# Rank rounds between the chunks of a projection, normalisation on VectorE with two store queues, features added by TensorE

## The chip, the cores and the metric

The kernel runs on one core of a Trainium2 chip. Its five engines (TensorE or PE, VectorE or DVE, ScalarE or ACT, GpSimd or POOL, SyncE or SP) run their own instruction streams and meet at semaphores. The metric is the time of one execution on the device in microseconds, lower is better. Times before are the median of 3 runs.

## What is computed

A graph layer over 6250 nodes with 256 features (each of one of 19 types) and 100,000 edges. Cut to what matters:

```
K, Q, V = typed_linear(x, Wk|Wq|Wv, b, node_type)       # a weight matrix per node type
att, v     = edge_msgs(K[src], Q[dst], V[src], e1, e2)  # 4 heads of 56, time features e
att_i, v_i = edge_msgs(K[dst], Q[src], V[dst], e2, e1)  # the same backwards
agg = segment_sum(v * seg_softmax(att), dst) + segment_sum(v_i * seg_softmax(att_i), src)   # plus time sums
o = typed_linear(concat(agg, agg), Wa, ba, node_type)
y = o + x;  yn = (y - mean(y)) / sqrt(var(y) + 1e-5) * gamma[type] + beta[type]
out = layernorm(x + yn)
```

## The kernel before, in words

`gnn_kernel` runs five parts one after the other, each a block that ends when all of its engines and stores are done: `prepare()`, `attend(0)`, `attend(1)`, `normalise()`, `output()`. Between the parts stands a barrier.

**prepare().** Edges and nodes are sorted on the chip. Its last stretch runs two things beside each other. VectorE and TensorE find each edge's place for the backward pass in 200 rounds (`EQ`): in a round, for each of two banks `b`, TensorE adds two bf16 matmuls into `bank[b]` (L555 with the hot vectors of the round before, L558 with the present ones), then VectorE reads out two streams of that bank (L950) and makes the next two hot vectors (L955). So each bank goes to and fro between the engines, and while VectorE has one, TensorE can have the other. In the same TensorE stream the 68 node tiles (`NN`) of 128 nodes are projected: two transposes of the gathered rows (L571), a bias matmul (L578) and one f32 matmul for each of `KC = 2` chunks of 128 features (L581, 479 columns; the trace shows each as two records). `body(it, many)` does four tiles and `many` rounds, 12 rounds in 16 of the 17 bodies and 8 in the last. `rounds(it, r0, r1)` places them by the list `cut`: of a group's three rounds one stands between transposes and bias matmul, two stand behind the projection. The semaphore `projected` releases ScalarE's copy of the row (L626), behind which GpSimd scatters it (L465), and SP's load of the weights of the tile after next (L375).

**attend(0), attend(1)** are the attention forth and back. No line of them is touched.

**normalise().** The sums of the two directions, `acc0` and `acc1` (128 partitions, `NW = 196` windows, 56 columns a head), are multiplied by the inverse of their weights, added, and stored into `agg_table`. It goes in `PARTS = 4` cuts of 49 windows. VectorE scales `acc0` (helper `scale`, L1531) and adds (L1555), GpSimd scales `acc1` (L1531) and adds the time features of 32 partitions (L1563). SP stores each part in four transfers, one a head (L1572), and one for the time columns (L1575). ScalarE issues the load of the output weights `w_out` at the start (L1540).

**output().** For each of the 68 tiles: GpSimd gathers `ax` (sums and features side by side, L1668), TensorE transposes the sums (`turn_sums`, L1699), ScalarE copies them (L1722), TensorE projects them into `y_ps` (`project`: bias L1705, two f32 chunks L1709). VectorE adds the features (L1760), makes features plus beta (L1763), takes statistics (`spread_of`, L1746 and L1749), and after ScalarE's root (L1729) applies the two normalisations (L1753, L1770, L1774, L1780); ScalarE writes the result (L1736), GpSimd scatters it (L1674). `loop` gives each engine a fixed order of stages with lags: VectorE does third (lag 1), second (lag 2), first (lag 3) in each turn, TensorE turns tile i + 5 and projects tile i + 4. `ax` is four deep, `y_ps` and `y` two.

## Time and profile before

| | us |
|---|---|
| median of 3 runs (5047.58 to 5057.99) | 5056.15 |
| the profiled execution | 5058.55 |
| its span, first to last instruction | 5056.5 |
| TensorE busy | 3863.2 (76%) |
| VectorE busy | 4133.7 (82%) |
| ScalarE busy | 2266.0 (45%) |
| GpSimd busy | 3108.1 (61%) |

Times inside a profile are microseconds from the start of the span. A row of the timeline has start, duration, engine, line, operation, output and inputs, how many instructions were merged, and in brackets how long the engine was idle before it and what ended that. SPq is SyncE's queue issuing transfers. Names such as `acc` for the output's tiles come from the memory that they are carved from.

### The profile page before, as it was taken

What the parts mean: (1) busy time and instruction counts of PE and PEld (TensorE: products, weight loads), DVE (VectorE), ACT (ScalarE), POOL (GpSimd) and SP (SyncE); (2) the same over time, 40 slices, a digit from 0 to 9 for tenths busy, and PEclk for the clock granted to TensorE, in tenths of its full rate; (3) what the DMA queues carried; (4) which work ended last, traced back from release to release, by engine and by line L of the source; (5) the groups of instructions that cost most, each with busy time, mean ns of one, the idle gap of its engine ahead of it and who ended that gap; (6) DMA issues with size and microseconds to landing.
All of it is one profiled execution on the core that took longest, in us unless ns stands there. A gap on an engine that the chain in (4) does not pass through costs nothing. (4 is left out here: it accounts for less than half of the span.)

```text
span 5056.5 us, 133234 instructions
## 1 busy us (share of the span) xinstructions
PE 3863.2 (76%) x32600; PEld 2335.1 (46%) x32601; DVE 4133.7 (82%) x13296; ACT 2266.0 (45%) x4671; POOL 3108.1 (61%) x4304
## 2 busy tenths in 40 slices
PE   1357775888878888888888888887688888888276
PEld 1223332554544554545555555554355555555133
DVE  5657774888888888888888888888688888888677
ACT  1101112666666666666666666666422222222133
POOL 4522222777777777777777777777744444444544
PEclk8579987888788888888887888788799999999555
DMA  7643335544444444444444444444355555544554
GB/s 151 186 128 107 111 100 162 152 150 148 150 147 146 148 147 146 147 146 142 146 144 145 142 142 138 141 135 106 102 140 141 140 142 141 140 133 125 141 157 127
DMA packets 494872, 705.14 MB, mean 139 GB/s; under 512 B 154517, under 2 KB 410746, under 8 KB 494689
## 3 DMA queue, kind: packets, MB, share of 16 engines
q0 software_dynamic: 127232, 390.85, 26.1%
q1 hardware_dynamic: 350050, 297.45, 21.1%
q10 hardware_dynamic: 17532, 16.20, 1.0%
q8 instruction: 21, 0.34, 0.0%
q14 instruction: 37, 0.30, 0.0%
HBM read 510.06 MB, written 234.01 MB: 147 GB/s over the span
## 5 line engine op out<-in xcount | busy, mean ns | idle before, releaser
L1158 POOL DMA_INDIRECT kvr<-node_rows,rowb x976 | 1117.3, 1145 | 335.1 <-issue 245.9
L1223 PE MATMUL e_ps<-table,hot_t 128*128 x1952 | 1011.3, 614 | 400.3 <-ACT rowb L1325 364.6
L1168 POOL DMA_INDIRECT back_rows<-rowb x976 | 1064.9, 1091 | 300.7 <-issue 288.6
L1223 PEld LDWEIGHTS e_ps<-table,hot_t 128*128 128x128 f32 x1952 | 360.4, 210 | 884.7 <-issue 884.4
L1325 ACT COPY rowb<-e_ps 128x446 f32<-128x446 f32 x976 | 492.8, 532 | 357.6 <-PE e_ps L1223 356.8
L1246 PEld LDWEIGHTS tp_ps<-less_ident,tops 128*128 128x128 f32 x3904 | 525.1, 201 | 261.2 <-DVE tops L1471 177.0
L1246 PE MATMUL tp_ps<-less_ident,tops 128*128 128x128 f32 x3904 | 564.1, 289 | 104.0 <-DVE tops L1471 103.9
L1238 PE MATMUL tp_ps<-masked,ident 128*128 128x512 f32 x976 | 629.7, 732 | 14.9 <-ACT weight L1318 1.0
L1180 POOL COPY acc<-accq 128x57 f32 x976 | 295.8, 303 | 555.4 <-DVE accq L1508 436.5
L1504 DVE SCALAR_TENSOR_TENSOR accq<-accq,keepf,av_ps 128x57 f32<-128x57 f32 x1952 | 504.8, 259 | 2.8 <-PE av_ps L1262 2.5
L1233 PE MATMUL st_ps<-ident,masked 128*128 128x128 f32 x1952 | 377.9, 325 | 134.0 <-DVE masked L1409 132.2
L1462 DVE TENSOR_REDUCE tmax<-st_ps 128x4 f32<-128x512 f32 x488 | 335.6, 688 | 158.7 <-PE st_ps L1233 158.1
L1508 DVE SCALAR_TENSOR_TENSOR accq<-accq,same,av_ps 32x32 f32<-32x32 f32 x1952 | 446.4, 229 | 0.0
L1262 PE MATMUL av_ps<-rowb,hot_w 128*32 128x32 f32 x3904 | 402.6, 207 | 0.0
L950 DVE CUSTOM_DVE_ANT_0 spare<-bank,hot 125x196 f32<-125x196 f32 x800 | 254.0, 353 | 155.3 <-PE bank L558 145.7
L1262 PEld LDWEIGHTS av_ps<-rowb,hot_w 128*32 128x32 f32 x3904 | 359.6, 124 | 0.0
L1318 ACT ACTIVATE weight<-tp_ps 128x512 f32<-128x512 f32 x488 | 287.1, 588 | 135.1 <-PE tp_ps L1246 135.1
L1306 ACT ACTIVATE far_w<-hot_w,less_big 128x128 f32<-128x128 f32 x488 | 192.1, 394 | 344.6 <-DVE hot_w L1397 344.6
L1233 PEld LDWEIGHTS st_ps<-ident,masked 128*128 128x128 f32 x1952 | 242.0, 160 | 195.8 <-DVE masked L1409 127.5
L1203 PEld LDWEIGHTS r_ps<-mix,rT 8*128 8x128 f32 x1952 | 316.1, 227 | 16.6 <-issue 2.3
L1291 ACT ACT_TABLE_LOAD x242 | 310.5, 1283 | 4.2
L1312 ACT ACT_TABLE_LOAD x242 | 310.5, 1283 | 4.2
(268 smaller groups left out, 7253.4 us busy)
## 6 DMA issues: line engine op xcount, KB each, us to landing
rowb<-back_rows SPq DMA_DIRECT2D x976, 132.5 KB
acc_slots<-accq SPq DMA_DIRECT2D x244, 178.0 KB, 2.4
w<-weights_all SPq DMA_DIRECT2D x68, 479.0 KB
rT<-etime SPq DMA_DIRECT2D x976, 3.5 KB
kvr<-node_rows,rowb POOLq DMA_INDIRECT x976
back_rows<-rowb POOLq DMA_INDIRECT x976
table<-node_rows ACTq DMA_DIRECT2D x2, 5463.5 KB, 31.5
w_both<-in_L_gnn_Wa_dram SPq DMA_DIRECT2D x19, 512.0 KB, 3.9
```

The costliest lines, as they stand in the source:

```text
L1158: nc.gpsimd.indirect_dma_start(kvr[j][:, tile, 0:ROWT], None, node_rows, bass.IndirectOffsetOnAxis(rowb[j][:, tile, ROWB - 1:ROWB].bitcast ...
L1168: nc.gpsimd.indirect_dma_start(back_rows, bass.IndirectOffsetOnAxis(rowb[j][:, tile, ROWB:ROWB + 1].bitcast(I32), 0), rowb[j][:, tile, VOF ...
L1203: mm = nc.tensor.matmul(r_ps[:, t, 0:3 * TD + 3], rT[j][:, t, :], mix[:], start=True, stop=True)
L1223: nc.tensor.matmul(e_ps[tile % 2][:, 0:2 * PART], hot_t[j][:, tile, :], table[:, at(blocks[tile]), :].rearrange("p o k -> p (o k)"), start ...
L1233: mm = nc.tensor.transpose(st_ps[:, t, :], masked[j][:, t, :], ident[:])
L1238: nc.tensor.matmul(tp_ps[:].rearrange("p t e -> p (t e)"), ident[:], masked[j][:].rearrange("p t e -> p (t e)"), start=True, stop=False, s ...
L1246: mm = nc.tensor.matmul(tp_ps[:, t, :], tops[:, now:now + 1].broadcast_to([P, P]), less_ident[:], start=False, stop=True, skip_group_check ...
L1262: mm = nc.tensor.matmul(into[0:WIN, t, HW:AW], hot_w[j][:, t, :], rowb[j][:, t, e0:e0 + TD], start=True, stop=True, skip_group_check=True, ...
L1325: nc.scalar.copy(rowb[j][:, tile, 0:ROWK].rearrange("p (c k) -> p c k", c=2)[:, :, 0:PART], e_ps[tile % 2][:, 0:2 * PART].rearrange("p (c ...
L1462: nc.vector.tensor_reduce(tmax[j][:], st_ps[:], AX.X, ALU.max).then_inc(S["tmax_done"], 1)
L1504: nc.vector.scalar_tensor_tensor(accq[j][:, t, 0:HW], old[:, 0:HW], keepf[j][:, t:t + 1], av[:, t, 0:HW], ALU.mult, ALU.add).then_inc(S["a ...
L1508: nc.vector.scalar_tensor_tensor(accq[j][0:WIN, t, HW:AW], old[0:WIN, HW:AW], same[j][:, t:t + 1], av[0:WIN, t, HW:AW], ALU.mult, ALU.add) ...
```

## The change

Three edits. In `prepare`, the two chunks of a node tile's projection are split: one of the group's rounds now stands between transposes and bias matmul, one between chunk 0 and chunk 1, one behind chunk 1; the cuts are equal thirds of a group. In `normalise`, GpSimd does nothing; VectorE does both scalings, the time sums and the add, in 7 parts of 28 windows; ScalarE's queue stores heads 0 and 1, SP's the time columns and then heads 2 and 3. In `output`, the features are added by a third accumulating f32 matmul with the identity into `y_ps`, L1760 and the tile `y` are gone, L1746 and L1770 read `y_ps`, which is now four banks deep, and TensorE waits for `scaled_made` of the tile four before in place of `y_made`. Two loads of a register (`value_load`) become `load_values`, which has no bounds check.

```diff
--- before.py
+++ after.py
@@ -564,7 +564,7 @@
                     for g in range(4):
                         i = 4 * it + g
                         h = g % 2
-                        cut = [many * g // 4, many * (2 * g + 1) // 8, many * (g + 1) // 4]
+                        cut = [many * (3 * g + c) // 12 for c in range(4)]
                         pe.wait_ge(x_in[g], 16 * it + 16)
                         wait(pe, turned_sb, i - 1)
                         for c in range(KC):
@@ -577,11 +577,12 @@
                         wait(pe, nrow_ready, i - 1)
                         nc.tensor.matmul(nrow_ps[h][:, 0:ROWT], ones_b[0:3, :], bias[h][:],
                                          start=True, stop=False)
-                        for c in range(KC):
-                            mm = nc.tensor.matmul(nrow_ps[h][:, 0:ROWT], xT[h][:, c, :], w[h][:, c, :],
-                                                  start=False, stop=(c == KC - 1))
-                        mm.then_inc(projected, 1)
+                        nc.tensor.matmul(nrow_ps[h][:, 0:ROWT], xT[h][:, 0, :], w[h][:, 0, :],
+                                         start=False, stop=False)
                         rounds(it, cut[1], cut[2])
+                        nc.tensor.matmul(nrow_ps[h][:, 0:ROWT], xT[h][:, 1, :], w[h][:, 1, :],
+                                         start=False, stop=True).then_inc(projected, 1)
+                        rounds(it, cut[2], cut[3])
 
                 body(0, min(RB, EQ))
                 if FULL > 1:
@@ -1524,12 +1525,21 @@
         inverted, scaled_0, scaled_1 = sem("inverted"), sem("scaled_0"), sem("scaled_1")
         time_ready, agg_ready, agg_stored, w_out_in = (sem("time_ready"), sem("agg_ready"), sem("agg_stored"),
                                                        sem("w_out_in"))
-        PARTS = 4
+        PARTS = 7
         cuts = [(NW * b // PARTS, NW * (b + 1) // PARTS) for b in range(PARTS)]
 
         def scale(eng, acc, n, w0, w1):
             return eng.tensor_tensor(acc[:, w0:w1, 0:DK], acc[:, w0:w1, 0:DK],
                                      inv[:, n, w0:w1].unsqueeze(2).broadcast_to([P, w1 - w0, DK]), ALU.mult)
+
+        by_window = agg_table[:, 0:D].rearrange("(w t) c -> t w c", t=WIN)
+
+        def store_heads(eng, b, heads):
+            w0, w1 = cuts[b]
+            eng.wait_ge(agg_ready, b + 1)
+            for h in heads:
+                eng.dma_start(by_window[:, w0:w1, DK * h:DK * h + DK],
+                              acc0[WIN * h:WIN * h + WIN, w0:w1, 0:DK]).then_inc(agg_stored, 16)
 
         with nc.Block() as block:
             @block.scalar
@@ -1539,6 +1549,8 @@
                 for c in range(KC):
                     act.dma_start(w_out[:, c], w_sums[:, c * P:(c + 1) * P, :].rearrange("t k n -> k t n")
                                   ).then_inc(w_out_in, 16)
+                for b in range(PARTS):
+                    store_heads(act, b, (0, 1))
                 act.wait_ge(w_out_in, 16 + 16 * KC)
 
             @block.vector
@@ -1550,29 +1562,20 @@
                 dve.wait_ge(inverted, 3)
                 for b, (w0, w1) in enumerate(cuts):
                     scale(nc.vector, acc0, 0, w0, w1).then_inc(scaled_0, 1)
+                    scale(nc.vector, acc1, 1, w0, w1).then_inc(scaled_1, 1)
+                    nc.vector.tensor_tensor(time1[:, w0:w1, :], time1[:, w0:w1, :], acc0[0:WIN, w0:w1, HW:AW],
+                                            ALU.add).then_inc(time_ready, 1)
                     dve.wait_ge(scaled_0, b + 1)
                     dve.wait_ge(scaled_1, b + 1)
                     nc.vector.tensor_tensor(acc0[:, w0:w1, 0:DK], acc0[:, w0:w1, 0:DK], acc1[:, w0:w1, 0:DK],
                                             ALU.add).then_inc(agg_ready, 1)
 
-            @block.gpsimd
-            def _(pool):
-                pool.wait_ge(inverted, 3)
-                for b, (w0, w1) in enumerate(cuts):
-                    scale(nc.gpsimd, acc1, 1, w0, w1).then_inc(scaled_1, 1)
-                    nc.gpsimd.tensor_tensor(time1[:, w0:w1, :], time1[:, w0:w1, :], acc0[0:WIN, w0:w1, HW:AW],
-                                            ALU.add).then_inc(time_ready, 1)
-
             @block.sync
             def _(sp):
-                by_window = agg_table[:, 0:D].rearrange("(w t) c -> t w c", t=WIN)
                 for b, (w0, w1) in enumerate(cuts):
-                    sp.wait_ge(agg_ready, b + 1)
-                    for h in range(HEADS):
-                        sp.dma_start(by_window[:, w0:w1, DK * h:DK * h + DK],
-                                     acc0[WIN * h:WIN * h + WIN, w0:w1, 0:DK]).then_inc(agg_stored, 16)
                     sp.wait_ge(time_ready, b + 1)
                     sp.dma_start(by_window[:, w0:w1, KW:D], time1[:, w0:w1, :]).then_inc(agg_stored, 16)
+                    store_heads(sp, b, (2, 3))
                 sp.wait_ge(agg_stored, 16 * 5 * PARTS)
         ctx.close()
 
@@ -1601,12 +1604,12 @@
             copies = [sb(f"{name}{n}", shape, dt) for n in range(depth)]
             return [copies[j % depth] for j in range(UO)]
 
-        def banks(name):
-            copies = [ctx.enter_context(nc.psum_tensor(f"{name}{n}", [P, 512], F32)) for n in range(2)]
-            return [copies[j % 2] for j in range(UO)]
+        def banks(depth, name):
+            copies = [ctx.enter_context(nc.psum_tensor(f"{name}{n}", [P, 512], F32)) for n in range(depth)]
+            return [copies[j % depth] for j in range(UO)]
 
         ax, gb, aggT = carve(4, 2 * D), carve(4, 2, D), carve(2, KC, P)
-        y, xb, z, res = carve(2, D), carve(2, D), carve(2, D), carve(4, D)
+        xb, z, res = carve(2, D), carve(2, D), carve(4, D)
         scaled = carve(1, D)[0]
         stats = [several(2, f"stats{n}_", [P, 6], F32) for n in range(2)]
         moments = [several(2, f"moments{n}_", [P, 2], F32) for n in range(2)]
@@ -1615,13 +1618,13 @@
         less_mean = several(2, "less_mean", [P, 1], F32)
         eps = sb("eps", [P, 1], F32)
         ones_3 = sb("ones_3", [3, P], BF16)
-        aggT_ps, y_ps = banks("aggT_ps"), banks("y_ps")
+        aggT_ps, y_ps = banks(2, "aggT_ps"), banks(4, "y_ps")
 
         ax_in = [sem(f"ax_in{j}") for j in range(UO)]
         gb_in = [sem(f"gb_in{j}") for j in range(UO)]
         stored = [sem(f"out_stored{j}") for j in range(UO)]
         set_up, turned, turned_sb, y_mm = sem("set_up"), sem("agg_turned"), sem("agg_turned_sb"), sem("y_mm")
-        y_made, xb_made, scaled_made, z_made = sem("y_made"), sem("xb_made"), sem("scaled_made"), sem("z_made")
+        xb_made, scaled_made, z_made = sem("xb_made"), sem("scaled_made"), sem("z_made")
         stats_made = [sem("stats_made0"), sem("stats_made1")]
         var_ready = [sem("var_ready0"), sem("var_ready1")]
         root_ready = [sem("root_ready0"), sem("root_ready1")]
@@ -1650,7 +1653,7 @@
             @block.sync
             def _(sp):
                 def load_rows(it, j, i):
-                    t = sp.value_load(type_of[0:1, at(i)], min_val=0, max_val=T - 1)
+                    t, = load_values(nc, ENG.SP, type_of[0:1, at(i)], T - 1)
                     wait_apart(sp, passed[0], (z_made, i - UO + 1))
                     for c, b in enumerate((gamma, beta)):
                         sp.dma_start(gb[j][:, c, :], b[at(t), :].rearrange("o n -> (o n)").partition_broadcast(P)
@@ -1664,7 +1667,7 @@
                 nc.gpsimd.memset(ones_3[:], 1.0).then_inc(set_up, 1)
 
                 def gather(it, j, i):
-                    wait_apart(pool, passed[2], (xb_made, i - UO + 1), (y_made, i - UO + 1))
+                    wait_apart(pool, passed[2], (xb_made, i - UO + 1), (y_mm, i - UO + 1))
                     nc.gpsimd.indirect_dma_start(
                         ax[j][:], None, agg_table, bass.IndirectOffsetOnAxis(node_ids_at(i)[:, 1:2], 0)
                     ).then_inc(ax_in[j], 16)
@@ -1691,7 +1694,7 @@
                 types = {}
 
                 def find_type(it, j, i):
-                    types[0] = pe.value_load(type_of[0:1, at(i)], min_val=0, max_val=T - 1)
+                    types[0], = load_values(nc, ENG.PE, type_of[0:1, at(i)], T - 1)
 
                 def turn_sums(it, j, i):
                     wait_apart(pe, passed[3], (ax_in[j], 16 * it + 16), (turned_sb, i - 1))
@@ -1701,15 +1704,16 @@
                     mm.then_inc(turned, 1)
 
                 def project(it, j, i):
-                    wait_apart(pe, passed[3], (turned_sb, i + 1), (y_made, i - 1))
+                    wait_apart(pe, passed[3], (turned_sb, i + 1), (scaled_made, i - UO + 1))
                     nc.tensor.matmul(y_ps[j][:, 0:D], ones_3[:],
                                      bias_out[:, at(types[0]), :].rearrange("p o n -> p (o n)"),
                                      start=True, stop=False)
                     for c in range(KC):
-                        mm = nc.tensor.matmul(y_ps[j][:, 0:D], aggT[j][:, c, :],
-                                              w_out[:, c, at(types[0]), :].rearrange("p o n -> p (o n)"),
-                                              start=False, stop=(c == KC - 1))
-                    mm.then_inc(y_mm, 1)
+                        nc.tensor.matmul(y_ps[j][:, 0:D], aggT[j][:, c, :],
+                                         w_out[:, c, at(types[0]), :].rearrange("p o n -> p (o n)"),
+                                         start=False, stop=False)
+                    nc.tensor.matmul(y_ps[j][:, 0:D], ident[:], ax[j][:, D:2 * D], start=False, stop=True
+                                     ).then_inc(y_mm, 1)
 
                 pe.wait_ge(set_up, 2)
                 loop(pe, [(find_type, 4), (turn_sums, 5), (project, 4)])
@@ -1743,7 +1747,7 @@
             def _(dve):
                 def spread_of(n, a, made, i, j):
                     wait_apart(dve, passed[4], (made, i + 1))
-                    nc.vector.bn_stats(stats[n][j][:], a[j][:]).then_inc(stats_made[n], 1)
+                    nc.vector.bn_stats(stats[n][j][:], a[j][:, 0:D]).then_inc(stats_made[n], 1)
                     wait(dve, inverted[n], i - 1)
                     wait_apart(dve, passed[4], (stats_made[n], i + 1))
                     nc.vector.bn_aggr(moments[n][j][:], stats[n][j][:]).then_inc(var_ready[n], 1)
@@ -1757,17 +1761,15 @@
                     dve.wait_ge(y_mm, i + 1)
                     dve.wait_ge(ax_in[j], 16 * it + 16)
                     wait(dve, z_made, i - 1)
-                    nc.vector.tensor_tensor(y[j][:], y_ps[j][:, 0:D], ax[j][:, D:2 * D], ALU.add
-                                            ).then_inc(y_made, 1)
                     dve.wait_ge(gb_in[j], 32 * it + 32)
                     nc.vector.tensor_tensor(xb[j][:], ax[j][:, D:2 * D], gb[j][:, 1, :], ALU.add
                                             ).then_inc(xb_made, 1)
-                    spread_of(0, y, y_made, i, j)
+                    spread_of(0, y_ps, y_mm, i, j)
 
                 def second(it, j, i):
                     invert(0, i, j)
                     dve.wait_ge(xb_made, i + 1)
-                    nc.vector.scalar_tensor_tensor(scaled[:], y[j][:], moments[0][j][:, 0:1], gb[j][:, 0, :],
+                    nc.vector.scalar_tensor_tensor(scaled[:], y_ps[j][:, 0:D], moments[0][j][:, 0:1], gb[j][:, 0, :],
                                                    ALU.subtract, ALU.mult).then_inc(scaled_made, 1)
                     dve.wait_ge(scaled_made, i + 1)
                     wait(dve, res_ready, i - 1)
```

## Rows read from the trace of the kernel before

**Rows 1.** Windows: stretch, us, busy PE, PEld, DVE, ACT, POOL (instructions), clock, DMA share, GB/s

```profile
294.00:808.00 514.00, 391.43 (x1274) 171.69 (x1274) 385.49 (x2416) 63.28 (x136) 132.49 (x133) 0.91 0.34 106
808.00:4685.00 3877.00, 3195.60 (x30500) 2011.41 (x30500) 3310.84 (x9895) 2074.17 (x4144) 2668.81 (x3927) 0.87 0.49 141
...
4762.00:5056.00 294.00, 199.86 (x476) 105.34 (x476) 220.21 (x748) 98.03 (x273) 136.88 (x138) 0.51 0.49 143
```

**Rows 2.** Waits of the rank stage: total us, times, longest us

```profile
DVE spare L950 <- PE bank L558: 145.7, 70, 28.2
```

**Rows 3.** Timeline around one projection at full clock, rank stage

```profile
486.21 0.33 PE L558 MATMUL bank<-hot,below_bf 125*125 125x392 bf16 x1
...
486.79 0.35 DVE L950 CUSTOM_DVE_ANT_0 spare<-bank,hot 125x196 f32<-125x196 f32 x1
...
487.40 0.37 PE L578 MATMUL nrow_ps<-bias,ones_b 3*128 3x479 bf16 x1
...
487.70 1.88 PE L581 MATMUL nrow_ps<-w,xT 128*128 128x479 f32 x4
...
489.42 0.33 PE L555 MATMUL bank<-hot,rest_bf 125*125 125x392 bf16 x1
...
489.91 0.33 PE L558 MATMUL bank<-hot,below_bf 125*125 125x392 bf16 x1
490.09 0.36 DVE L950 CUSTOM_DVE_ANT_0 spare<-bank,hot 125x196 f32<-125x196 f32 x1 [1.38 <-PE bank L558]
...
491.16 0.38 PE L555 MATMUL bank<-hot,rest_bf 125*125 125x392 bf16 x1 [0.92 <-DVE hot L955]
```

**Rows 4.** Timeline at half clock; groups by line: busy us, mean ns, idle before

```profile
516.12 3.45 PE L581 MATMUL nrow_ps<-w,xT 128*128 128x479 f32 x4
...
L581 PE MATMUL nrow_ps<-w,xT 128*128 128x479 f32 x272 | 154.8, 699 | 0.0
```

**Rows 5.** Timeline of the normalisation

```profile
4688.43 3.02 DVE L1531 TENSOR_TENSOR acc<-acc,inv 128x2744 f32<-128x2744 f32 x1
...
4696.20 18.66 DVE L1555 TENSOR_TENSOR acc<-acc 128x2744 f32<-128x2744 f32 x1 [4.76 <-POOL acc L1531]
...
4740.38 3.02 DVE L1555 TENSOR_TENSOR acc<-acc 128x2744 f32<-128x2744 f32 x1
...
4756.08 2.49 SPq L1575 DMA_DIRECT2D agg_table<-time  x1
4762.61 0.10 POOL L1663 MEMSET eps<- 128x1 f32 x1 [31.12 <-POOLq L1534]
```

**Rows 6.** Windows of the normalisation; DMA queues: packets, MB, share of 16 engines

```profile
4695.00:4700.00 5.00, 0.00 (x0) 0.00 (x0) 3.79 (x1) 0.00 (x0) 5.00 (x3) 0.50 1.10 348
4745.00:4750.00 5.00, 0.00 (x0) 0.00 (x0) 0.00 (x0) 0.00 (x0) 0.00 (x0) 0.50 0.79 151
...
q1 hardware_dynamic: 31728, 6.47, 41.4%
```

**Rows 7.** Timeline of VectorE in the output: first, middle, last tiles

```profile
4777.24 0.48 DVE L1774 SCALAR_TENSOR_TENSOR acc<-acc,inverse 128x256 f32<-128x256 f32 x1
...
4903.49 0.42 DVE L1760 TENSOR_TENSOR acc<-y_ps,acc 128x256 f32<-128x256 f32 x1
4903.83 0.41 DVE L1763 TENSOR_TENSOR acc<-acc 128x256 f32<-128x256 f32 x1
...
5047.75 0.48 DVE L1774 SCALAR_TENSOR_TENSOR acc<-acc,inverse 128x256 f32<-128x256 f32 x1
```

**Rows 8.** TensorE in the output: timeline, start of two tiles; waits

```profile
4771.06 0.66 PE L1699 MATMUL aggT_ps<-ident,acc 128*128 128x128 f32 x2 [1.85 <-DMA acc<-agg_table,node_ids]
...
4773.84 0.63 PE L1699 MATMUL aggT_ps<-ident,acc 128*128 128x128 f32 x2
...
PE aggT_ps L1699 <- DMA acc<-agg_table,node_ids: 61.9, 56, 2.6
```

**Rows 9.** DMA issues of the page: count, KB each, median us to landing

```profile
w_both<-in_L_gnn_Wa_dram SPq DMA_DIRECT2D x19, 512.0 KB, 3.9
```

## The prediction

> **What bounds the kernel now.** I read the trace by stage first, because the three edits lie in three different stages and 77% of the span is touched by none of them. The busy time by stage [rows 1] is to be read with its second column: the last part of the preparation (ranks beside the node projection) takes 514 us with VectorE at 385 and TensorE at 391; attention takes 3877 us and no line of it changes; the output takes 294 us with VectorE at 220 of them and TensorE's granted clock at 0.51, that is at 1.2 GHz nearly throughout. Normalisation is the 77 us between attention and output.
>
> In the rank stage neither engine is full, so the waits come next. VectorE waits 145.7 us for the `bank` matmuls, in 70 waits, the longest 28.2 us [rows 2]. That one is the start of the stage. The other 69 hold 117.5 us, and there are 68 node tiles: about one wait a tile. The timeline shows what it is [rows 3]. In a normal step VectorE takes one pair of banks after the other with no wait; after a tile's projection (L578, L581), which holds TensorE from 487.40 to the next rank matmul at 489.42, VectorE starts 1.38 us late. Right after that TensorE is idle itself: it has caught up both banks and waits 0.92 us for the next hot vectors before 491.16. So the stage loses time to one long interruption while an idle gap stands directly behind it.
>
> In normalisation the timeline [rows 5] shows that VectorE and GpSimd slow each other: the same 2744-element add takes 18.66 us beside GpSimd and 3.02 us alone. The chain is VectorE, then SP's stores, then 4.0 us from the last issue (4756.08 + 2.49 = 4758.57) to the first instruction of the output at 4762.61.
>
> In the output the period of a tile is (5047.75 - 4777.24) / 67 = 4.04 us, L1774 to L1774 [rows 7]. VectorE's own instructions and the latencies between them fill it; TensorE waits for gathered rows in nearly every tile, 61.9 us in 56 waits [rows 8], so it is ahead and not the bound.
>
> **Ranks: the change part by part.** One 479-column f32 chunk is two of the four records of L581. Their 1.88 us and the 2.02 us from the bias matmul to the next rank matmul give 0.40 us a record, so 0.80 us a chunk at the full clock. Moving chunk 1 behind the next round takes 0.80 us out of the break that VectorE waits on: the wait falls from 1.38 to 0.58. Put back one round later it meets the 0.92 us of idle. It needs 0.80 plus up to 0.2 for changing between f32 and bf16 (what 2.02 has over 0.30 for the bias and 1.60), so the next rank matmul is late by 0 to 0.1. VectorE's margin at that point: in the normal step its bank is complete at 486.21 + 0.33, the start follows 0.18 later (489.91 to 490.09 behind the break), thus 486.72, and VectorE is free at 486.79, a margin of 0.07. So the second break costs about 0.06 and the tile wins 0.74.
>
> With TensorE at 1.2 GHz a chunk takes 1.6: L581 takes 3.45 us in such a tile, and the busy time of the line, 154.8 us over 68 tiles against 68 x 1.88 = 127.8, makes 27 / 1.57 = 17 tiles of that kind [rows 4]. There the first break gives 1.6 and the second, over an idle gap of 0.92, takes about 0.75, so 0.85 a tile. Sum: 51 x 0.74 + 17 x 0.85 = 52. The last four tiles have only 8 rounds in the body; the new cuts put no round between their transposes and the bias matmul, so TensorE waits there for ScalarE's copy, some 0.6 us. They lose about 1 us instead of winning 3. **Rank stage: -48 us.** Bounds: if the second break hides nothing but what the first one hides, the gain is only the 0.64 us (2.02 - 1.38) that a break absorbs, less changeover, 28 to 43; if every tile wins its whole chunk, 58.
>
> What moves with it: `projected` comes one round, about 1.9 us, later. Behind it stand ScalarE's copy of the row, GpSimd's scatter, and SP's load of the weights for the tile after next. That load has at least 9 us until its use (two tiles of 6.8 us less the projection's new length of some 4). The nearest transfer, 512 KB from the same queue, lands in 3.9 us [rows 9]. Cover enough; it would cost only beyond 9 us. The end of the stage hangs on VectorE's last round and keeps its 6 us tail.
>
> **Normalisation.** VectorE gets everything: per part three operations of 28 x 56 = 1568 elements and one of 28 x 32 = 896. Alone, 2744 elements take 3.02 us [rows 5], or 1.04 ns an element with 0.16 fixed, of which 0.08 shows between operations that don't depend on each other. 5600 x 1.04 + 4 x 0.08 = 6.14 us a part, 43.0 for seven, from 4688.43 to 4731.4; before, it ended at 4743.4. The stores were behind that: 20 of them, 31,728 packets and 6.47 MB [rows 6]. Now part 1 is ready at 4694.6 and not at 4714.8, and the last part is 896 packets a transfer. Per part 0.92 MB in 6.14 us asks for 150 GB/s, exactly what SP's queue alone gave, 151 GB/s at a DMA share of 0.79 [rows 6]. The w_out load ran at a share of 1.10, so two queues can hold more than one. With two queues each has two transfers of the last part to issue after the last add: SP's last one of 1568 packets took 2.49 us [rows 5], so 896 take 1.4 and two 2.8; with the 4.0 us tail that is 4738.2. I add 1.4 us for what is queued behind w_out on ScalarE's queue: 19 x 256 x 256 floats are 4.98 MB, at 348 GB/s [rows 6] 14.3 us from its issue near 4686, so it is there until about 4700.5. **Normalisation: 4762.6 to 4739.6, -23 us**; bounds -15 (the second rival) and -26.
>
> The Trainium skill ("DMA: Bandwidth & Descriptors", Issuing engines are not separate DMA queues) says that issuing from several engines only saves the sequencer's time, as all run on the same 16 DMA engines. The share of 0.79 in the row leaves a fifth of those engines unused, so here that issue time may be what counts; if the rule holds for the rate too, the result is the second rival's.
>
> **Output.** L1760 goes. From its start to L1763's it held VectorE 0.34 us (4903.49 to 4903.83), its 0.42 us overlapping the next. L1746 and L1770 now read PSUM; L1760 read PSUM and took 0.42 against L1763's 0.41 from SBUF, so 0.01 each [rows 7]. One more wait stands ahead of L1763, at most 0.02. The period falls by 0.30 to 3.74, over 67 tiles 20 us. The first tile comes 0.9 us later, as TensorE adds the features before it. **Output: -19 us.** Bounds -9 and -23. Four `y_ps` banks free TensorE of the wait for VectorE, and it did not wait there before. That SP and TensorE read the type without a bounds check changes only issue time of engines that are ahead: nothing.
>
> The Trainium skill ("VectorE: DVE Perf Modes", The TRN2 errata) gives a PSUM source 120 fixed cycles against 58 from SBUF, 65 ns. By that the two reads would cost 0.13 us a tile, 9 us in all, and the output would win about 11; the row shows 10 ns, and I take the row.
>
> What covers the added matmul is TensorE's lead. At 1.2 GHz its tile is 2.78 us back to back (4771.06 to 4773.84) [rows 8]; L1709's four records take 0.44 to 0.47 each, two more are 0.88 to 0.94, so 3.66 to 3.72 against VectorE's 3.74. The cover is almost used up.
>
> **Sum.** 48 + 23 + 19 = 90 us off the profiled execution's 5058.55 gives 4968.6. That execution lies 2.4 us above the median of the runs shown, so 4966.
>
> **The rivals.** First: the second break stalls VectorE nearly as the first does. For it: a margin of only 0.07 us. Against it: the idle of 0.92 stands in the trace. The ranks then win about 28, total 70: 4986. Second: the stores stay at 151 GB/s whatever the queues, and share the engines with w_out: 6.47 MB / 0.151 = 43 us from the first store at 4693, plus the 7.5 us that w_out still needs: 4743.5, with the tail 4747.5. Normalisation wins 15: 4974. Third: TensorE becomes the bound of the output. If a record costs more than 0.48 us where the next doesn't overlap it (they are shown at up to 0.8), the tile comes near 4.0 and the output wins nothing: 4985. Against it: a busier TensorE may be granted 2.4 GHz, where this vanishes. Fourth, on the other side: the weight load, released a round later, lands after its use. It decides from a landing of 9 us; to eat the 90 us it must take 9 + 90 / 68 = 10.3 us, with the time then 5061 or more, say 5075 at 10.6. Against it: 3.9 us for 512 KB [rows 9], and no wait for `w` among the waits of the stage.
>
> **How the numbers follow.** Forecast 0.49, first rival 0.19, second 0.12, third 0.14, fourth 0.03, and 0.03 for shifts in attention that nothing here foresees. The range takes in each single rival and two of them together: at the top ranks 28, normalisation 16, output 9, that is 53 off, 5003; at the bottom 58 + 26 + 23 = 107, 4949, and a few us for execution spread (5047.6 to 5058.0 before). All but the fourth are faster by far more than 0.2% (10 us), which is about what a measurement can tell from no change; the unforeseen 0.03 is shared out. Faster 0.94, same 0.02, slower 0.04.
>
> **What would show it.** Ranks: the stage some 48 us shorter, about 0.6 us of wait a tile for VectorE in the full-clock tiles behind chunk 0, next to none behind chunk 1. Normalisation: VectorE's four operations a part in 6.1 us without gaps, the DMA share over 0.8. Output: a period of 3.74, L1746 on PSUM at 0.43, TensorE with less than 0.2 us of wait a tile. The prediction is wrong if VectorE waits over 0.3 us behind chunk 1, if stores trail the last add by over 10 us, or if VectorE waits for TensorE in the output.

## The result, and the profile after

The changed kernel takes 4934.99 us (median of 4 runs, 4927.97 to 4945.98) against 5054.82 us (4 runs, 5047.58 to 5057.99): a ratio of 0.9772, with the 95% interval 0.9759 to 0.9784. That is 120 us less. The forecast was 90 us less, 4966, with a range from 4944 to 5003. The direction is right, and the time lies below the range: the prediction of the size was wrong. The profiled execution has a span of 4933.5 us (4935.96 as a time), 123.0 less than the profiled one of before.

Where it went, read from the starts of the first and last instructions of each stage in the two traces:

| stage, us | before | after | difference | forecast |
|---|---|---|---|---|
| start to the first rank round | 295.4 | 299.8 | +4.4 | 0 |
| rank rounds | 511.8 | 425.3 | -86.5 | -48 |
| attention | 3870.7 | 3869.2 | -1.5 | 0 |
| normalisation | 77.4 | 52.9 | -24.5 | -23 |
| output | 293.9 | 279.2 | -14.7 | -19 |

With 0.2 for a barrier between them this is the 123. Two of the three terms are within 5 us; the rank term missed by 38. The table compares two single executions. How much of the 38 belongs to the execution chosen as before is taken up with the experiments. The windows of the changed kernel, in the columns of [rows 1] (stretch, us, busy PE, PEld, DVE, ACT, POOL, clock, DMA share, GB/s):

```profile
298.00:726.00 428.00, 353.63 (x1274) 155.50 (x1274) 383.42 (x2417) 63.20 (x136) 132.03 (x133) 0.99 0.42 127
726.00:4601.00 3875.00, 3202.50 (x30500) 2016.34 (x30500) 3311.31 (x9892) 2073.24 (x4144) 2665.85 (x3927) 0.87 0.49 141
4601.00:4660.00 59.00, 0.00 (x0) 0.00 (x0) 46.02 (x31) 0.00 (x0) 4.18 (x7) 0.50 1.00 203
4660.00:4933.00 273.00, 177.90 (x612) 110.99 (x612) 198.23 (x680) 103.00 (x273) 135.70 (x132) 0.82 0.65 152
```

In the rank stage VectorE's busy time is that of before, 383 us. TensorE's is 38 us smaller with the same 1274 instructions, and its granted clock is 0.99 where it was 0.91. In the output TensorE has 612 instructions where it had 476 and yet is busy for less, 178 against 200 us, with the clock at 0.82 where it was 0.51. The change removes VectorE's work there (220 to 198) as foreseen, and also alters the clock in both stages in which TensorE's stream was edited.

The wait that [rows 2] named, in the changed kernel (total us, times, longest us):

```profile
DVE spare L951 <- PE bank L558: 61.0, 55, 28.8
```

Without the 28.8 of the start, 32.2 us in 54 waits are left of 117.5 in 69. Sorted by size, before: 18 waits over 1.6 us (58.9 us together), 37 of 1.0 to 1.6, one of 0.81, 13 under 0.7. After: none over 1.6, 5 of 1.0 to 1.6, 49 under 0.7.

The timeline around one projection, in the manner of [rows 3] (start, duration, engine, line, operation, in brackets the idle time before it and its cause):

```profile
459.32 0.33 PE L558 MATMUL bank<-hot,below_bf 125*125 125x392 bf16 x1
...
459.58 0.37 PE L578 MATMUL nrow_ps<-bias,ones_b 3*128 3x479 bf16 x1
...
459.88 1.07 PE L580 MATMUL nrow_ps<-w,xT 128*128 128x479 f32 x2
...
460.79 0.33 PE L555 MATMUL bank<-hot,rest_bf 125*125 125x392 bf16 x1
...
461.45 0.97 PE L583 MATMUL nrow_ps<-w,xT 128*128 128x479 f32 x2
461.46 0.36 DVE L951 CUSTOM_DVE_ANT_0 spare<-bank,hot 125x196 f32<-125x196 f32 x1 [0.58 <-PE bank L558]
...
462.75 0.33 PE L558 MATMUL bank<-hot,below_bf 125*125 125x392 bf16 x1
...
463.32 0.36 DVE L951 CUSTOM_DVE_ANT_0 spare<-bank,hot 125x196 f32<-125x196 f32 x1
```

The first break costs VectorE 0.58 us, as worked out. The first rank matmuls behind chunk 1 (L583) end with that of 462.75, and VectorE's read of this bank at 463.32 has no wait ahead of it, as worked out too. What the prediction didn't have is the clock: apart from two chunks at the very start of the stage (at 300.5 and 303.6 us), no chunk runs at the half clock any more.

### The profile page after: what moved, and what is told of

It reads as the page before. It is cut to its first block and busy times, and to the rows that moved or that the text cites. A ratio compares the mean times of both kernels' runs of the same rounds, so it can differ in the third digit from the quotient of the medians.

```text
span 4933.5 us, 133261 instructions
## 1 busy us (share of the span) xinstructions
PE 3809.3 (77%) x32736; PEld 2329.1 (47%) x32737; DVE 4103.2 (83%) x13248; ACT 2270.0 (46%) x4671; POOL 3064.2 (62%) x4296
```

## The experiments

**The three edits one by one.** First the split of the projection alone, in the kernel before:

```diff
-                        cut = [many * g // 4, many * (2 * g + 1) // 8, many * (g + 1) // 4]
+                        cut = [many * (3 * g + c) // 12 for c in range(4)]
...
+                        rounds(it, cut[1], cut[2])
+                        nc.tensor.matmul(nrow_ps[h][:, 0:ROWT], xT[h][:, 1, :], w[h][:, 1, :],
+                                         start=False, stop=True).then_inc(projected, 1)
+                        rounds(it, cut[2], cut[3])
```

> The kernel before with only the split of the projection. The change as a whole took 120 us off; its rank stage lost 86 us in the profile. Theory (granted clock): the split keeps TensorE at its full clock in this stage (0.99 against 0.91), so the split alone gives 80 to 90 us, with about 32 us of waits of VectorE for the bank matmuls beside the start. Rival (break length alone): the clock was an accident of one profile, the split alone gives the forecast 48 us, and the rest came from elsewhere.

Measured: 4976.02 us against 5053.4, ratio 0.9841 (0.982 to 0.9863). The rank stage takes 425.3 us, the same as with all three edits.

```profile
296.00:722.00 426.00, 352.84 (x1272) 154.82 (x1270) 382.88 (x2416) 63.16 (x136) 131.64 (x132) 0.99 0.42 127
```

So nothing of the other two edits is needed for it: the split by itself removes the slow tiles, except for the same two chunks at the start. Over the medians the split wins 77 us (by the interval 69 to 91). The 86.5 us of the table are more, because the rank stage of the execution profiled as before was a long one, as the next two profiles show.

Then normalisation and output alone, each the hunk of the diff for its part:

```diff
-        PARTS = 4
+        PARTS = 7
...
+                for b in range(PARTS):
+                    store_heads(act, b, (0, 1))
```

> The kernel before with only the new normalisation. Theory: the edits are additive, this one gives 24 to 25 us, its stage 53 us in place of 77, and the output behind it starts as slowly as in the changed kernel (some 1 us later after the barrier). Rival: part of it is given back in the output, 15 to 20 us.

```diff
-                    nc.vector.tensor_tensor(y[j][:], y_ps[j][:, 0:D], ax[j][:, D:2 * D], ALU.add
-                                            ).then_inc(y_made, 1)
...
+                    nc.tensor.matmul(y_ps[j][:, 0:D], ident[:], ax[j][:, D:2 * D], start=False, stop=True
+                                     ).then_inc(y_mm, 1)
```

> The kernel before with only the new output. Theory: 14 to 17 us less, a period of 3.78 us a tile, and a granted clock of TensorE near 0.8 in the output in place of 0.51. Rival (VectorE alone sets the period, 3.74): 19 to 20 us less.

Normalisation alone: 5017.98 us, ratio 0.9926 (0.9904 to 0.9949). Its stage takes 52.9 us where it took 77.4, which accounts for 24.5 of the 35 us (26 to 49 by the interval). The rest lies outside its stage: its rank stage, in which no line differs from before, took 495.9 us in this profile, with the clock at 0.95 and 12 waits over 1.6 us where the other profile had 18. Whether this is chance or follows from the edit in some way isn't shown; the three edits alone win 77, 35 and 18 us, 11 more than together. Output alone: 5035.18 us, ratio 0.9963 (0.995 to 0.9976), its stage 276.8 us, and again an untouched rank stage at 502.9 us with 14 slow tiles. The number of half-clock tiles of the old order thus differs between these three profiles, from 12 to 18, and with it the stage by 16 us.

**Is it the clock? Fill the idle time.** If short idle times of TensorE let the clock fall, then matmuls that compute nothing of use, put into them in the old order, must keep it up without shortening any break. A first version put six bf16 matmuls of 224 columns into each tile's one long gap, behind the catch-up round:

```diff
-                        rounds(it, cut[1], cut[2])
+                        rounds(it, cut[1], cut[1] + 1)
+                        for _ in range(6):
+                            nc.tensor.matmul(xT_ps[h][:, 2 * P:4 * P - 32], ones_b[:], fill_b[:, 0:2 * P - 32],
+                                             start=True, stop=True)
+                        rounds(it, cut[1] + 1, cut[2])
```

> The kernel before, its projection in one piece, with six bf16 matmuls of 224 columns (some 0.56 us at full clock) written to an unused part of PSUM in the idle gap behind each projection's first round. The breaks are as long as before, only TensorE's idle gap is filled. Theory (clock): the granted clock of the rank stage rises from 0.91 towards 1.0, the tiles with a wait of 2.3 to 3.8 us go, and 25 to 36 us are won. Rival (break length alone): no gain, 0 to 10 us slower.

Measured: 5040.63 us, ratio 0.9967 (0.9957 to 0.9977); the stage 495.1 us, clock 0.95, 11 slow tiles. It is faster than before, but with as many slow tiles as normalisation alone had by itself (12), so this run decides nothing. The second version fills the smaller gaps as well: eight matmuls behind the catch-up round, three between the banks of each other two rounds.

```diff
+                def fill(h, times):
+                    for _ in range(times):
+                        nc.tensor.matmul(xT_ps[h][:, 2 * P:4 * P - 32], ones_b[:], fill_b[:, 0:2 * P - 32],
+                                         start=True, stop=True)
...
+                            if b == 0:
+                                fill(h, between)
...
+                        rounds(it, cut[1], cut[1] + 1)
+                        fill(h, 8)
+                        rounds(it, cut[1] + 1, cut[2], h, 3)
```

> The kernel before, projection in one piece, with 14 small bf16 matmuls a tile in TensorE's idle gaps of the rank stage: 8 behind the catch-up round, 3 between the banks of each of the other two rounds, some 1.3 of the 1.7 us idle at full clock. Breaks as long as before. Theory (clock): granted clock 0.97 or more, few tiles with a wait over 1.6 us (18, 12 and 14 in the profiles of this unchanged stage, 11 with the smaller fill), 20 to 36 us faster than the kernel before. Rival (the fills themselves or the break decide): no fewer slow tiles, no gain beyond the 13 us of the smaller fill, or slower.

Measured: 5025.87 us, ratio 0.9939 (0.9923 to 0.9955). The window of the rank stage, in the columns of above, and two lines of its timeline:

```profile
296.00:772.00 476.00, 440.00 (x2211) 248.39 (x2209) 384.41 (x2416) 63.24 (x136) 131.72 (x133) 1.00 0.38 114
```

```profile
475.35 1.88 PE L589 MATMUL nrow_ps<-w,xT 128*128 128x479 f32 x4
...
477.74 0.36 DVE L962 CUSTOM_DVE_ANT_0 spare<-bank,hot 125x196 f32<-125x196 f32 x1 [1.38 <-PE bank L564]
```

TensorE gets 937 more instructions, the clock is 1.00, and the stage is 37 us shorter than that of [rows 1]. The break is the old one, 1.38 us of wait behind a projection of 1.88, but one tile alone waits over 1.6 us. VectorE's waits sum to 81.2 us. This is the price of the old order with the full clock nearly throughout: 36 of its 117.5 us of waits were the clock's in that profile. What the split saves on top is 81.2 - 32.2 = 49 us. The medians give the same split of the gain: filling wins 28 us (23 to 39 by the interval), the split alone 77, which leaves 49 for the shorter breaks. So over several executions the clock's share is nearer to 28 than to 36.

**The same from the other side: empty the gap.** In the changed kernel chunk 1 stands where TensorE was idle. Without it (this kernel leaves chunk 1 out of every projection, so the rows lack the second half of the features) the gap is back, and TensorE has less to do and one break less.

```diff
                         nc.tensor.matmul(nrow_ps[h][:, 0:ROWT], xT[h][:, 0, :], w[h][:, 0, :],
-                                         start=False, stop=False)
-                        rounds(it, cut[1], cut[2])
-                        nc.tensor.matmul(nrow_ps[h][:, 0:ROWT], xT[h][:, 1, :], w[h][:, 1, :],
                                          start=False, stop=True).then_inc(projected, 1)
-                        rounds(it, cut[2], cut[3])
+                        rounds(it, cut[1], cut[3])
```

> The changed kernel with chunk 1 of the node projection left out (half of the projection's sum is missing). The break that VectorE waits on stays as it is, bias and chunk 0; TensorE's idle gap behind the catch-up round is empty again and its busy share in the rank stage falls from 0.83 to about 0.70. Theory (the filled gap keeps the clock): half-clock tiles come back, granted clock 0.9 or less, waits of 0.6 us for most tiles and 1.3 us and more for the others, so the rank stage is not shorter than the changed kernel's 425 us but up to 20 us longer, with less work. Rival (a short break alone keeps the clock): granted clock stays at 0.99 and the stage takes 420 to 425 us.

Measured: 4992.93 us, ratio to before 0.9878 (0.986 to 0.9895). It is 58 us slower than the changed kernel, with less work.

```profile
300.00:777.00 477.00, 374.60 (x1134) 155.85 (x1133) 384.84 (x2407) 62.92 (x135) 131.14 (x132) 0.80 0.38 113
```

```profile
446.04 1.97 PE L580 MATMUL nrow_ps<-w,xT 128*128 128x479 f32 x2
...
448.84 0.36 DVE L948 CUSTOM_DVE_ANT_0 spare<-bank,hot 125x196 f32<-125x196 f32 x1 [1.53 <-PE bank L558]
...
449.97 0.59 PE L555 MATMUL bank<-hot,rest_bf 125*125 125x392 bf16 x1 [0.66 <-DVE hot L953]
```

With 140 TensorE records fewer than in the changed kernel TensorE is busy for 375 us and not 354. Its clock is 0.80; the chunk shown ran at 1.2 GHz, 1.97 us for what took 1.07, and 23 waits are over 1.6 us. A theory in which only the length of the break counts has no place for that: the break is the same bias matmul and chunk 0 as in the changed kernel. What of TensorE's stream the clock follows isn't settled. In each of these kernels the idle gaps and the work change together, and the sum of the idle time alone doesn't order the clocks: by the windows the old order has 514.00 - 391.43 = 123 us without a matmul at 0.91, this one 477.00 - 374.60 = 102 us at 0.80.

**Can the first break be made shorter still?** The bias matmul needs neither ScalarE's copy nor the features. Moved right behind the transposes, it leaves one bare chunk in the break:

```diff
-                        rounds(it, cut[0], cut[1])
                         pe.wait_ge(w_in[h], 32 * (2 * it + g // 2) + 32)
-                        pe.wait_ge(turned_sb, i + 1)
                         wait(pe, nrow_ready, i - 1)
                         nc.tensor.matmul(nrow_ps[h][:, 0:ROWT], ones_b[0:3, :], bias[h][:],
                                          start=True, stop=False)
+                        rounds(it, cut[0], cut[1])
+                        pe.wait_ge(turned_sb, i + 1)
```

> The changed kernel with the bias matmul moved ahead of the group's first round, behind the transposes. Theory (a break costs what it exceeds about 0.64 us by): the break behind the first round shrinks from 1.22 to 0.92, its wait from 0.56 to 0.26 us; transposes and bias together, some 0.8 us, cost 0.1 to 0.2. So 5 to 13 us faster than the changed kernel, waits beside the start 18 to 28 us in place of 32. Rival (every break has a fixed price): no gain, or a few us slower.

Measured: 4907.58 us (5 runs, 4900.62 to 4918.78), ratio 0.9712 (0.9695 to 0.973), faster than both kernels. The window of the stage and its wait:

```profile
298.00:699.00 401.00, 337.15 (x1269) 155.97 (x1267) 383.03 (x2409) 62.85 (x135) 130.78 (x132) 1.00 0.45 135
```

```profile
DVE spare L951 <- PE bank L558: 32.3, 6, 28.5
```

Its timeline around the first chunk:

```profile
447.39 0.33 PE L558 MATMUL bank<-hot,below_bf 125*125 125x392 bf16 x1
...
447.55 0.97 PE L580 MATMUL nrow_ps<-w,xT 128*128 128x479 f32 x2
...
448.36 0.33 PE L555 MATMUL bank<-hot,rest_bf 125*125 125x392 bf16 x1
...
448.52 0.44 DVE L956 TENSOR_SCALAR hot<-iota_b,key 125x196 bf16<-125x196 bf16 x2
...
449.04 0.36 DVE L951 CUSTOM_DVE_ANT_0 spare<-bank,hot 125x196 f32<-125x196 f32 x1
```

Only 3.8 us of waits are left beside the start's, in place of 32.2, and VectorE is busy for 383 of 401 us. From the last rank matmul ahead of the chunk to the first behind it the break is 0.97 us (447.39 to 448.36) where the changed kernel has 1.47 (459.32 to 460.79). The theory was right in kind and too small in size: taking the bias matmul out shortened the break by 0.50 us and not 0.30, and that is nearly all of the 0.58 that VectorE felt. The 0.08 left, from 448.96, when the hot vectors are done (448.52 + 0.44), to the read at 449.04, is too short to appear in the sum of waits. That the change between bf16 and f32 is what costs the 0.20 above the bias matmul's own place isn't shown by a run.

**Do two store queues matter?** All five transfers of a part on SP's queue, in the changed kernel:

```diff
-                for b in range(PARTS):
-                    store_heads(act, b, (0, 1))
...
-                    store_heads(sp, b, (2, 3))
+                    store_heads(sp, b, (0, 1, 2, 3))
```

> The changed kernel with all 35 stores of the normalisation on SP's queue. Theory (a queue alone holds 151 GB/s): stores start at about 8 us of the stage and need 43 us and a tail, so the stage takes 57 to 62 us in place of 53, 4 to 9 us slower. Rival (the queues don't matter, VectorE's 43 us set the end): 0 to 2 us slower.

Measured: 4933.41 us, ratio 0.9758 (0.9742 to 0.9774), the time of the changed kernel. The normalisation takes 55.5 us where two queues take 52.9. Windows with two queues and then with one, in the columns of above; the second window of one queue holds the end of VectorE's last add, at 4646.20:

```profile
4610.00:4620.00 10.00, 0.00 (x0) 0.00 (x0) 10.00 (x7) 0.00 (x0) 0.00 (x0) 0.50 1.15 335
4620.00:4630.00 10.00, 0.00 (x0) 0.00 (x0) 10.00 (x8) 0.00 (x0) 0.00 (x0) 0.50 1.35 188
4630.00:4645.00 15.00, 0.00 (x0) 0.00 (x0) 15.00 (x11) 0.00 (x0) 0.00 (x0) 0.50 1.16 173
```

```profile
4620.00:4630.00 10.00, 0.00 (x0) 0.00 (x0) 10.00 (x8) 0.00 (x0) 0.00 (x0) 0.50 0.95 161
4640.00:4650.00 10.00, 0.00 (x0) 0.00 (x0) 6.20 (x5) 0.00 (x0) 0.00 (x0) 0.50 0.86 165
```

One queue carries 161 GB/s, enough for a part every 6.1 us. What the second queue adds (188 GB/s in the same stretch) is worth 2.6 us at the end of the stage and can't be seen in the whole time. So the gain of this edit doesn't come from the second queue. The timelines put half of it in VectorE's work, 42.8 us in place of 55.0 (4688.43 to 4743.40), and half in the time from its last add to the output, 6.8 in place of 19.2, as stores begin 20 us earlier and the last part is smaller. How much the seven parts do and how much the work taken from GpSimd, no run separates.

**Does the identity matmul hold the output back?** In its place an eight-column bf16 matmul that nobody reads (the features are then missing from the sum):

```diff
-                    nc.tensor.matmul(y_ps[j][:, 0:D], ident[:], ax[j][:, D:2 * D], start=False, stop=True
-                                     ).then_inc(y_mm, 1)
+                                         start=False, stop=(c == KC - 1))
+                    nc.tensor.matmul(aggT_ps[j][:, 2 * D - 8:2 * D], ones_3[:], bias_out[:, 0, 0:8],
+                                     start=True, stop=True).then_inc(y_mm, 1)
```

> The changed kernel without the identity matmul of the output (the features are missing from y, so the result lacks that term; a bf16 matmul of 8 columns keeps the semaphore). VectorE's work is the same. Theory (TensorE is the bound of a tile when its clock is at 1.2 GHz): the period falls from 3.78 to 3.6 or 3.65 us, VectorE's own pace, 8 to 13 us less. Rival (VectorE alone sets 3.78): period 3.75 to 3.8, no gain beyond 2 us at the stage's start.

Measured: 4931.72 us, ratio 0.9756 (0.9737 to 0.9775); period 3.773 us against 3.782, output 278.7 against 279.2.

```profile
4660.00:4930.00 270.00, 210.20 (x544) 112.81 (x544) 198.11 (x680) 102.62 (x273) 136.70 (x134) 0.50 0.63 156
```

Without it TensorE is granted 1.2 GHz throughout and is busy for 210 us; with it 0.82 and 178 us. The time is the same. By itself this run could hide two effects that cancel, a matmul less and a lower clock. But in the changed kernel VectorE waits for the identity matmul (L1715) only 1.4 us in all, and without it no matmul stands in the list of VectorE's waits there. So neither the matmul nor the clock sets the period here.

**Can a higher clock in the output pay?** The kernel with the early bias, and six bf16 matmuls of 256 columns behind each tile's projection:

```diff
                     nc.tensor.matmul(y_ps[j][:, 0:D], ident[:], ax[j][:, D:2 * D], start=False, stop=True
                                      ).then_inc(y_mm, 1)
+                    for _ in range(6):
+                        nc.tensor.matmul(aggT_ps[j][:, D:2 * D], ones_3[:], bias_out[:, 0, :], start=True, stop=True)
```

> The version with the bias matmul ahead (4907.6 us), and six extra bf16 matmuls of 256 columns a tile in the output, to an unused part of PSUM, behind each projection. Theory (a busier TensorE is granted 2.4 GHz, as in the rank stage): granted clock of the output from 0.85 to 0.95 and more, period 3.6 to 3.7, 5 to 12 us less than without the fill. Rival (at 1.2 GHz the fill is 1.3 us more on an engine that is the bound): the stage stays at half clock, period 4.5 and more, 50 us slower.

Measured: 4921.18 us (5 runs, 4914.12 to 4940.43), ratio 0.9749 (0.9727 to 0.9771), 13.6 us above the kernel without them, though the two intervals just touch. The clock went only from 0.85 to 0.88, the period from 3.773 to 3.857 us, and the output from 279.5 to 282.8. That explains 3 us of the difference; 4 more lie ahead of the first rank round, where nothing differs, so how much slower it is stays open. That it is not faster is clear. A full clock in the output, which the theory wanted, wasn't reached, so this run doesn't price it. Filling paid where an engine waited for TensorE, as VectorE did in the ranks, and here VectorE hardly does.

## Why the prediction was right and wrong

**What bounds the stage of the ranks: right.** One long interruption a tile with an idle gap behind it. The first break's wait, 1.38 to 0.58, was measured at 0.58 in the tile shown; the second break, for which 0.06 was taken, shows no wait. At the full clock the split saves 49 us over 68 tiles, 0.72 a tile against the 0.74 of the working. The first rival, a second break that stalls like the first, is out.

**The 17 half-clock tiles: here the prediction failed.** The term "17 x 0.85" took their number as fixed and asked only what the split saves in such a tile. They were an outcome of the order itself. The rows held both halves of it: [rows 3] TensorE idle for 0.92 us, [rows 1] a clock of 0.91. Filling the gaps brings the clock to 1.00 in the old order, emptying one in the new order brings it to 0.80; the split fills the long one with useful work, and the clock is 0.99. That is worth 36 us of VectorE's waits in the profile, so the term for the ranks was mis-sized: 48 us taken, 86.5 measured (49 by shorter breaks, 36 by the clock, 1 left over). Part of this excess is the one execution that was read: the old order's rank stage took 495.9 to 511.8 us in three profiles, and the longest is that of before. By the medians the term is 77 us, 29 above what was taken, nearly all of the 30 by which the forecast missed.

The Trainium skill ("TensorE: Matmul & The Clock Gate", A second HAM failure mode: psum-queue depth-cycling) tells of a kernel in which TensorE pauses shortly between groups of matmuls while it goes through its PSUM banks, so that its clock swings between the two levels and throughput is lost. By that rule the slow tiles belong to the pauses, and the prediction should have had a rival in which they go. The clocks of 0.91 before, 1.00 with the gaps filled and 0.80 with one emptied agree with it.

**The last four tiles: wrong, and small.** They were to lose 1 us. In the old order they waited 2.32, 1.42, 1.36 and 1.39 us; in the new one, as the timeline shows,

```profile
706.91 0.36 DVE L951 CUSTOM_DVE_ANT_0 spare<-bank,hot 125x196 f32<-125x196 f32 x1 [1.17 <-PE bank L558]
...
711.91 0.36 DVE L951 CUSTOM_DVE_ANT_0 spare<-bank,hot 125x196 f32<-125x196 f32 x1 [1.21 <-PE bank L558]
```

and two more of 1.22 and 1.21. TensorE does sit idle ahead of the bias matmul of these tiles, four times and at most 0.6 us, but this takes the place of the old wait and doesn't add to it.

**Weight load and `projected` a round later: right.** No wait for `w` appears among the waits of the stage; the fourth rival is out.

**Normalisation: right in size.** 24.5 us against 23. The timeline shows a part in the 6.1 us that were worked out (6.14), with no gap on VectorE:

```profile
4604.70 3.49 DVE L1532 TENSOR_TENSOR acc<-acc,inv 128x1568 f32<-128x1568 f32 x2
4608.11 1.07 DVE L1566 TENSOR_TENSOR time<-time,acc 32x896 f32<-32x896 f32 x1
4609.11 1.77 DVE L1570 TENSOR_TENSOR acc<-acc 128x1568 f32<-128x1568 f32 x1
...
4645.76 1.77 DVE L1570 TENSOR_TENSOR acc<-acc 128x1568 f32<-128x1568 f32 x1
...
4647.56 0.90 SPq L1541 DMA_DIRECT2D agg_table<-acc  x2
4654.30 0.10 POOL L1666 MEMSET eps<- 128x1 f32 x1 [53.22 <-POOLq L1544]
```

Seven parts take 4604.70 to 4647.53, 42.8 us against 43.0. From the last add to the output it is 6.8 us where 8.2 were taken: the last issues took 0.90 and not 2.8, the tail behind them 5.8 and not 4.0, and the 1.4 added for ScalarE's queue isn't visible. So the steps of this stretch were wrong in both directions, and it is partly luck that their sum is near. The second rival (one rate whatever the queues) asked for 4747.5 in the old trace, 7.9 later than the forecast, and is out by the 188 GB/s; but its core, that a second queue matters little, holds: 2.6 us.

**Output: the period nearly right, the start not.** 3.782 against 3.74 us, so 17 us and not 20 over 67 periods. L1760 is gone with its 0.34, and reading PSUM takes VectorE no more time, as the groups of the stage show (busy us, mean ns), with TensorE's wait for gathered rows below them:

```profile
L1772 DVE SCALAR_TENSOR_TENSOR acc<-y_ps,moments,acc 128x256 f32<-128x256 f32 x67 | 32.4, 484 | 2.3
...
L1750 DVE BATCH_NORM_STATS2 stats<-acc 128x6 f32<-128x256 f32 x67 | 28.6, 427 | 10.4 <-DVE acc L1776 9.5
L1765 DVE TENSOR_TENSOR acc<-acc 128x256 f32<-128x256 f32 x67 | 28.5, 425 | 9.6 <-issue 5.3 <-PE y_ps L1715 1.4
L1750 DVE BATCH_NORM_STATS2 stats<-y_ps 128x6 f32<-128x256 f32 x67 | 28.5, 425 | 0.1
...
PE aggT_ps L1702 <- DMA acc<-agg_table,node_ids: 72.5, 49, 4.1
```

The same operation takes 425 ns from `y_ps` and 427 from SBUF. The 65 ns more for a PSUM source, an estimate from the Trainium skill's figures ("VectorE: DVE Perf Modes", The TRN2 errata), are not in these rows, and the row was the better guide. The missing 0.04 us a tile lies in small idle times of VectorE, such as the 9.6 us ahead of L1765 (5.3 of them without a visible cause, 1.4 for L1715); which of them are new isn't settled. The third rival, TensorE as the bound, is out by the run without the identity matmul. TensorE's cover, called almost used up, wasn't: less than 0.2 us of its wait a tile was expected, and it waits 72.5 us in 49 waits for gathered rows, more than a microsecond a tile. The working priced its tile at 1.2 GHz, and the clock is 0.82.

The start of the output, from its block to the first L1776, took 17.1 us where 14.6 were before and 15.5 expected. With the new output alone it was 14.3, with the new normalisation alone 14.7, with one store queue 15.3, in four kernels with both edits and two queues 17.1 to 18.0 and in a fifth 15.6. What makes it longer stays open. So does the start of the whole kernel, 295.3 to 301.1 us in all these profiles, where no line differs; it is part of what two single profiles can't be compared by.

## What to carry to other kernels

Where two engines hand a buffer to and fro, look for the longest foreign piece in the faster one's stream and for idle time near it; cut the piece and lay its parts into the idle time, and move what needs no late input (a bias) out of the break altogether. Before a number of half-clock instructions is put into a sum as given, ask whether the change alters TensorE's idle times: if so, work the term out with none of them and with more of them, and let the range hold both. A cheap test is to fill the gaps with matmuls that nobody reads; it tells the clock's share from that of the order.

## What the runs showed of the hardware that was not expected

- With idle times below one microsecond, repeated in every tile, TensorE lost its full clock in 12 to 18 of 68 tiles, a different number in each of three profiles of the same order: 0.91 to 0.95, then 0.99 with chunk 1 in the gap, 1.00 with nearly all filled, 0.80 with chunk 1 taken out again.
- Added work can be free. In the output one more f32 matmul a tile lifts the clock from 0.50 to 0.82, and TensorE's busy time falls from 210 to 178 us, with the time in all unchanged.
- A bf16 bias matmul ahead of an f32 one weighed more here than its own place: moved out of the break it shortens that by 0.50 us, where the bias matmul and the first chunk start only 0.30 us apart.
- The 128x1568 add takes VectorE 1.77 us in each of the seven parts, the first ones beside 335 GB/s of transfers. The 18.66 us of [rows 5] for 2744 elements thus didn't come from the traffic, which was 348 GB/s there; GpSimd beside it is what is left. It doesn't slow every operation: VectorE's scaling at 4688.43 took the same 3.02 us as the add that ran alone, with GpSimd's first scaling beside it.
